# Fewer, fuller matrix products around an attention and expert kernel: bias, gate, fold and class sums

**Profiler page.** The page is one execution under the profiler, slowest core; times in us unless marked ns, Lnnn a source line. Parts: engine busy times, 40 slices in busy tenths (PEclk is TensorE's granted clock), DMA queues, the critical chain, the costliest instruction groups (busy, mean ns, idle before and its releaser), DMA issues.

```text
span 290.8 us, 6121 instructions
## 1 busy us (share of the span) xinstructions
PE 265.0 (91%) x2509; PEld 125.2 (43%) x2509; DVE 190.0 (65%) x363; ACT 189.0 (65%) x224; POOL 120.8 (42%) x87
## 2 busy tenths in 40 slices
PE   0899999998999798897989999899999999999974
PEld 0754434345655465564766333233223322242424
DVE  3264577958887787778969677868762566292153
ACT  0113634659869778769987686876678567767710
POOL 1012520595895773985921323530732023340330
PEclk9999999999999799999999999999999999999996
DMA  7999991101000100000000000001000000001001
GB/s 163 276 329 341 273 197 31 38 2 37 2 2 2 37 2 2 0 2 3 2 2 2 1 2 0 0 2 37 0 2 0 20 19 2 0 1 38 0 2 36
DMA packets 18311, 13.90 MB, mean 48 GB/s; under 512 B 7884, under 2 KB 17486, under 8 KB 18284
## 3 DMA queue, kind: packets, MB, share of 16 engines
q1 hardware_dynamic: 13636, 9.06, 13.4%
q10 hardware_dynamic: 4648, 4.46, 5.5%
HBM read 11.68 MB, written 1.05 MB: 44 GB/s over the span
## 4 chain that ended last, share of the span: by engine, by line
PE 57%; DVE 17%; ACT 12%; DMA 5%; issue 5%; SPq 2%; POOL 2%; DVEq 0%; ACTq 0%; POOLq 0%
PE ps L1832 14%; PE ps L1812 7%; PE ps L1598 6%; DMA xs<-x_dram 5%; PE ps L1399 4%; PE ps L1617 4%; PE ps L1814 4%; ACT xs L644 3%; PE ps L1569 3%; ACT xs L659 3%; DVE xs L1190 2%; DVE mpart L968 2%; PE ps L1624 1%; DVE chosen L1045 1%; PE ps L1429 1%
## 5 line engine op out<-in xcount | busy, mean ns | idle before, releaser
L1339 POOL TENSOR_TENSOR xs<-xs 128x1024 f16<-128x1024 f32 x24 | 51.3, 2152 | 21.3 <-ACT xs L659 19.9
L1369 POOL TENSOR_TENSOR xs<-xs 128x1024 f32<-128x1024 f32 x11 | 26.1, 2368 | 49.5 <-DVE xs L1190 49.5
L718 ACT ACTIVATE xs<-ps,b_sb 128x1024 f32<-128x1024 f32 x32 | 33.9, 1111 | 15.3 <-PE ps L1815 15.3
L644 ACT ACTIVATE xs<-ps 128x1024 f16<-128x1024 f32 x32 | 33.2, 1037 | 6.9 <-PE ps L1598 6.6
L1190 DVE TENSOR_TENSOR xs<-ps,xs 128x512 f32<-128x512 f32 x30 | 19.3, 683 | 28.1 <-PE ps L1832 20.4
L968 DVE TENSOR_REDUCE mpart<-ps 128x1 f32<-128x512 f32 x48 | 31.5, 688 | 8.0 <-PE ps L1569 7.9
L1812 PE MATMUL ps<-FA,WA 128*128 128x512 f16 x128 | 33.3, 381 | 1.7 <-ACT xs L659 1.3
L659 ACT ACTIVATE xs<-ps 128x1024 f32<-128x1024 f32 x32 | 33.2, 1038 | 1.9 <-POOL xs L1339 1.9
L1399 PE MATMUL ps<-xs,G 128*64 128x512 f32 (+1 forms) x160 | 33.0, 544 | 1.1 <-DVE G L783 0.9
L1832 PE MATMUL ps<-xs,w_sb 128*64 128x512 f32 x128 | 30.8, 602 | 0.7 <-DVE xs L1190 0.7
L718 ACT ACTIVATE QA<-ps,b_sb 128x1024 f32<-128x1024 f32 x16 | 16.9, 1110 | 11.3 <-PE ps L1815 11.3
(11 more groups left out here) (237 smaller groups left out, 534.9 us busy)
## 6 DMA issues: line engine op xcount, KB each, us to landing
xs<-x_dram ACTq DMA_DIRECT2D x3, 1024.0 KB, 16.4
xs<-x_dram SPq DMA_DIRECT2D x3, 1024.0 KB, 19.2
w1f<-w_dram SPq DMA_DIRECT2D x2, 512.0 KB, 16.1
out_dram<-h_tok SPq DMA_DIRECT2D x3, 256.0 KB
wf_sb<-wf_dram SPq DMA_DIRECT2D x1, 630.0 KB
xs<-x_dram SPq DMA_DIRECT2D x1, 576.0 KB, 9.4
xs<-x_dram ACTq DMA_DIRECT2D x1, 576.0 KB, 10.8
KA<-ktab_dram SPq DMA_DIRECT2D x4, 128.0 KB, 12.0
```

The source lines that it names most:

```text
L644: nc.scalar.activation(Phi[:, t % PART_RING, :], banks(2 * (t % 2), 2), ACT.Exp).then_inc(phi_done, 1)
L718: nc.scalar.activation(hid(x), banks(2 * (x % 2), 2), ACT.Gelu, bias=b1_sb[:, n:n + 1], scale=1.0 / WSCALE).then_inc(gelu_done, 1)
L1339: nc.gpsimd.tensor_tensor(Plo[:, t % PART_RING, :], P32[:, t % P_RING, :], Phi[:, t % PART_RING, :], ALU.subtract).then_inc(plo_done, 1)
```

**Starting point.**

- time, median of 3 runs (lowest to highest): 290.68 us (290.27 to 293.06)
- the profiled execution's own time; its span: 292.63 us; 290.8 us
- busy share: PE, DVE, ACT, POOL: 91%, 65%, 65%, 42%
- chain that ended last: PE, DVE, ACT, DMA, issue: 57%, 17%, 12%, 5%, 5%
- granted TensorE clock, mean: 0.986

**Reference program.**

```python
# x: (4, 64, 128, 64); D = 64; 1024 tokens and one class token for each of 4 batches; E = 8 experts, H = 256
h = tok(x, W)                                     # DFT of patches, then one linear map to 64
h = concat([cls_tok, h], axis=1)
n = layernorm(h)
Q, K, V = n @ Wq.T + bq, n @ Wk.T + bk, n @ Wv.T + bv
h = h + softmax(Q @ K.T / 8 + bias(beta)) @ V     # bias: cosines of the distance, periods 24 and 720
n = layernorm(h)
g = n @ Wg + bg                                   # the gate: 8 logits
w = softmax of the two largest of g, 0 elsewhere
h = h + sum_e w[e] * (gelu(n @ W1[e] + b1[e]) @ W2[e] + b2[e])
```

**Change tried.** Projections: the bias stands in rows 64 to 127 of the low weights, and the low product takes `xB`, a copy of the high half of `xT` with ones below it. Gate: the two parts of the weights lie side by side as 16 columns, and VectorE adds the two halves in one more step. Fold: the low part of `b2` lies in rows 16 to 23 beside the high part, and the expert weights stand twice in `wcur`. Class sums: V is the stationary operand and the probabilities are the moving one, two products for each tile where there were three; VectorE adds the two parts, and one product turns the result. The expert weights of batch 0 are now finished before the class token's sum is divided.

```diff
+        xB = FA[:, 0:SEQ]
+            sp.wait_ge(b2_lo, 1)
+            for g in range(2):
+                for h in range(2):
+                    at = 64 * h + 32 * g
+                    sp.dma_start(B2A[at + 16:at + 16 + E, h, :], B2B[at:at + E, h, :]).then_inc(b2_moved, 16)
...
-            nc.scalar.activation(bias16[:, :], bp_sb[:, :], ACT.Copy, scale=WSCALE).then_inc(proj_w_hi, 1)
+            nc.scalar.activation(WPl[64:128, :], bp_sb[64:128, :], ACT.Copy, scale=WSCALE).then_inc(proj_w_hi, 1)
...
+            def take_again(k, n):
+                dve.wait_ge(xT_copied, k + 1)
+                nc.vector.tensor_copy(xB[0:64, 0:n], xT[0:64, 0:n]).then_inc(xB_copied, 1)
+            take_again(0, CROWS)
...
             split_low(0)
+            take_again(1, SEQ)
             pad(2)
...
-            for i in range(1, 4):
+            for i in range(1, 3):
                 first_maxima(i)
+            take_again(2, SEQ)
+            first_maxima(3)
...
             all_maxima(0)
+            take_again(3, SEQ)
...
             for b in range(B - 1):
+                if b == 1:
+                    take_again(B, SEQ)
...
# gate_ranks: one more step, so all later steps are numbered one higher
-                step(q, 1, nc.vector.scalar_tensor_tensor(lg, ps[:, gate_bank(q), 0:E * n].rearrange("p (t e) -> p t e", e=E), 1.0 / WSCALE,
+                by_part = ps[:, gate_bank(q), 0:2 * E * n].rearrange("p (t g e) -> p g t e", g=2, e=E)
+                step(q, 1, nc.vector.scalar_tensor_tensor(lg, by_part[:, 0], 1.0 / WSCALE,
                                                           bg_sb[:, :].unsqueeze(1).broadcast_to([128, n, E]), ALU.mult, ALU.add))
+                step(q, 2, nc.vector.scalar_tensor_tensor(lg, by_part[:, 1], 1.0 / WSCALE, lg, ALU.mult, ALU.add))
...
# gate_weights
-                nc.vector.tensor_copy(wcur[:, s, 0, 0:E], weights[:, s, :]).then_inc(w_ready, 1)
+                twice = weights[:, s, :].unsqueeze(2).broadcast_to([128, n, 2, E])
+                part = [wcur[:, s, g, :].rearrange("p t (r e) -> p t r e", r=2)[:, :, :, 0:E] for g in range(2)]
+                nc.vector.tensor_copy(part[0], twice).then_inc(w_ready, 1)
...
+            dve.wait_ge(cq_cols, 1)
+            nc.vector.tensor_reduce(Pzsum[:, :], ps[0:D + 1, 7, 0:2 * B].rearrange("p (b g) -> p b g", g=2), AX_X, ALU.add).then_inc(cq_summed, 1)
+            gate_weights(0)
             dve.wait_ge(cq_acc, 1)
             nc.vector.reciprocal(rcls[:, :], ps[0:B, 7, D:D + 1]).then_inc(cq_recip, 1)
             dve.wait_ge(cq_recip, 1)
             nc.vector.scalar_tensor_tensor(mine, ps[0:B, 7, 0:D], rcls[:, :], mine, ALU.mult, ALU.add).then_inc(cq_added, 1)
-            gate_weights(0)
...
# project_queries_keys
-                    to = ps[:, 6 + c // 512, 0:m]
-                    nc.tensor.matmul(to, WPh[:, 0:2 * D], xT[:, c:c + m], start=True, stop=False)
-                    nc.tensor.matmul(to, WPl[:, 0:2 * D], xT[:, c:c + m], start=False, stop=False)
-                    last = nc.tensor.matmul(to, bias16[:, 0:2 * D], ones16[:, 0:m], start=False, stop=True)
+                    nc.tensor.matmul(ps[:, 6 + c // 512, 0:m], WPh[:, 0:2 * D], xT[:, c:c + m], start=True, stop=False)
+                pe.wait_ge(xB_copied, k + 1)
+                for c in range(0, n, 512):
+                    m = min(512, n - c)
+                    last = nc.tensor.matmul(ps[:, 6 + c // 512, 0:m], WPl[:, 0:2 * D], xB[:, c:c + m], start=False, stop=True)
...
# project_values
-                    nc.tensor.matmul(to, xT[:, i * 128:i * 128 + rows], WPl[:, 2 * D:3 * D], start=False, stop=False)
-                    last = nc.tensor.matmul(to, ones16[:, 0:rows], bias16[:, 2 * D:3 * D], start=False, stop=True)
+                    last = nc.tensor.matmul(to, xB[:, i * 128:i * 128 + rows], WPl[:, 2 * D:3 * D], start=False, stop=True)
...
# gate
-                    for g, W in enumerate((GA, GB)):
-                        last = nc.tensor.matmul(ps[:, gate_bank(q), at:at + E], FA[:, 128 * i:128 * i + 128], W[:, :], start=(g == 0), stop=(g == 1))
+                    last = nc.tensor.matmul(ps[:, gate_bank(q), at:at + 2 * E], FA[:, 128 * i:128 * i + 128], GW[:, :, :].rearrange("p g e -> p (g e)"), start=True, stop=True)
...
# class_sums, and class_turn
-                    for g, (PX, VX) in enumerate(((Pzh, Vh), (Pzh, Vl), (Pzl, Vh))):
-                        nc.tensor.matmul(ps[0:B, 7, 0:D + 1], PX[:, at:at + B], VX[:, u, :], start=(u == 0 and g == 0), stop=False)
-                nc.tensor.matmul(ps[0:B, 7, 0:D + 1], Pzc[:, :], Vc[0:1, :], start=False, stop=True).then_inc(cq_acc, 1)
+                    at = 2 * (u // TILES)
+                    nc.tensor.matmul(ps[0:D + 1, 7, at:at + 2], Vh[:, u, :], Pz[:, :, u], start=(u == 0), stop=False, skip_group_check=True)
+                    nc.tensor.matmul(ps[0:D + 1, 7, at:at + 1], Vl[:, u, :], Pz[:, 0, u:u + 1], start=False, stop=False, skip_group_check=True)
+                nc.tensor.matmul(ps[0:D + 1, 7, 0:2 * B:2], Vc[0:1, :], Pzc[:, :], start=False, stop=True, skip_group_check=True).then_inc(cq_cols, 1)
+            def class_turn():
+                pe.wait_ge(cq_summed, 1)
+                nc.tensor.matmul(ps[0:B, 7, 0:D + 1], Pzsum[:, :], ident32[0:D + 1, 0:D + 1], start=True, stop=True).then_inc(cq_acc, 1)
...
# fold_sum
-                    nc.tensor.matmul(to, weights_of_tile(b, i), B2A[:, i // 4, :], start=False, stop=False)
-                    last = nc.tensor.matmul(to, weights_of_tile(b, i), B2B[:, i // 4, :], start=False, stop=True)
+                    last = nc.tensor.matmul(to, weights_of_tile(b, i), B2A[:, i // 4, :], start=False, stop=True)
...
# beside_first
                 elif u == 1:
-                    pe.wait_ge(cq_added, 1)
+                    class_turn()
                     transposed_weights(0)
                 elif u == 2:
+                    pe.wait_ge(cq_added, 1)
```

More of the change, by code:

```diff
@@ L40 @@
 QSCALE = D ** -0.5
-GATE_STEPS = 14
+GATE_STEPS = 15
 CROWS = 3 * TILES
@@ L127, in build @@
         Pz32 = sb("Pz32", [128, B * TILES])
-        Pzh = sb("Pzh", [128, B * 33], F16)
-        Pzl = sb("Pzl", [128, B * 33], F16)
+        Pz = sb("Pz", [128, 2, B * TILES], F16)
+        Pzsum = sb("Pzsum", [D + 1, B])
         Pzc = sb("Pzc", [1, B])
@@ L146, in build @@
         wgf = sb("wgf", [128, E])
-        GA = sb("GA", [128, E], F16)
-        GB = sb("GB", [128, E], F16)
+        GW = sb("GW", [128, 2, E], F16)
         bg_sb = sb("bg_sb", [128, E])
@@ L221, in build @@
         xT_copied = sem("xT_copied")
+        xB_copied = sem("xB_copied")
         qk_done = sem("qk_done")
@@ L263, in build @@
         cq_exp = sem("cq_exp")
+        cq_cols = sem("cq_cols")
+        cq_summed = sem("cq_summed")
         cq_acc = sem("cq_acc")
@@ L272, in build @@
         b2_lo = sem("b2_lo")
+        b2_moved = sem("b2_moved")
         n2_T = sem("n2_T")
@@ L460, in _ @@
             for g in range(2):
-                sp.dma_start(bp_sb[32 * g:32 * g + 1, 0:2 * D], wqk[D:D + 1, :]).then_inc(proj_w_landed, 16)
-                sp.dma_start(bp_sb[32 * g:32 * g + 1, 2 * D:3 * D], wv[D:D + 1, :]).then_inc(proj_w_landed, 16)
+                sp.dma_start(bp_sb[64 + 32 * g:64 + 32 * g + 1, 0:2 * D], wqk[D:D + 1, :]).then_inc(proj_w_landed, 16)
+                sp.dma_start(bp_sb[64 + 32 * g:64 + 32 * g + 1, 2 * D:3 * D], wv[D:D + 1, :]).then_inc(proj_w_landed, 16)
             for b in range(1, B):
@@ L608, in split_weights @@
                 act.wait_ge(gate_w_landed, 64)
-                nc.scalar.activation(GA[:, :], wgf[:, :], ACT.Copy, scale=WSCALE).then_inc(w1_hi, 1)
+                nc.scalar.activation(GW[:, 0, :], wgf[:, :], ACT.Copy, scale=WSCALE).then_inc(w1_hi, 1)
                 act.wait_ge(b2_landed, 64)
@@ L675, in class_exponentials @@
             def class_exponentials():
-                act.wait_ge(consts_set, 5)
                 act.wait_ge(cq_scored, 1)
                 nc.scalar.activation(Pz32[:, :], ps[:, 6, 0:B * TILES], ACT.Exp).then_inc(cq_exp, 1)
-                nc.scalar.activation(diagonal(Pzh), ps[:, 6, 0:B * TILES].rearrange("p (b t) -> p b t", b=B), ACT.Exp).then_inc(cq_exp, 1)
+                nc.scalar.activation(Pz[:, 0, :], ps[:, 6, 0:B * TILES], ACT.Exp).then_inc(cq_exp, 1)
                 nc.scalar.activation(Pzc[:, :], ps[0:1, 6, B * TILES:B * TILES + B], ACT.Exp).then_inc(cq_exp, 1)
@@ L822, in _ @@
             dve.wait_ge(proj_w_hi, 2)
-            nc.vector.scalar_tensor_tensor(WPl[:, :], wp_sb[:, :], WSCALE, WPh[:, :], ALU.mult, ALU.subtract).then_inc(proj_w_lo, 1)
-            nc.vector.scalar_tensor_tensor(bias16[32:64, :], bp_sb[32:64, :], WSCALE, bias16[32:64, :], ALU.mult, ALU.subtract).then_inc(proj_w_lo, 1)
+            nc.vector.scalar_tensor_tensor(WPl[0:64, :], wp_sb[0:64, :], WSCALE, WPh[0:64, :], ALU.mult, ALU.subtract).then_inc(proj_w_lo, 1)
```

(63 more changed lines are left out.)

6 lines of the change are left out of this document (removed).

**Estimate beforehand.** TensorE was taken to bound most of the kernel (busy 91% of the span, 57% of the chain). Savings of 0.9 + 3.0 less 0.9 and 0.6 gave 2.4 us, so 288.3 us, between 286.0 and 291.0.

**Effect.** Run time went up by 1.3%.

The changed kernel took 295.24 us (median of 4 runs, 294.36 to 296.26) against 290.70 us of the kernel before: a ratio of 1.0126, 95% interval 1.008 to 1.0172. It is slower by over 1%, and above the predicted range of 286.0 to 291.0 us. The profiled execution took 294.86 us, its span is 293.1 us (290.8 before). TensorE is busy 3.3 us less (261.7 for 265.0), and the span is 2.3 us longer. The medians differ by 4.5 us: the kernel before was profiled in one of its longer executions (292.63 us, mean clock 0.986), so the two profiles show about half of that.

What follows compares the result with a forecast made beforehand.

Steps and rivals of the forecast that it cites:

- half of the class sums' gain: Expert stage: half of what the class sums save becomes a wait for the expert weights of batch 0, 0.6 us lost.
- Narrow products: Class sums: 64 one-column products at 0.025 us each, plus a turn of about 0.2 us, save 1.3 us.
- Gate and fold: Expert stage: 32 gate products fewer are worth 0.8 us of TensorE, 32 fold products fewer 1.0 us.
- one more step of each gate: Expert stage: VectorE's added dependent step is on the chain for three gates, 0.3 us each, 0.9 us lost.
- the prediction's strongest rival: Expert stage paced by VectorE's gate and wider copies, maxima delayed: 292.5 us; slower by over 1% had chance 0.10.
- The projections: Projections: fewer TensorE products, the low one waiting for a copy, save 0.3 us in each of three batches, 0.9 us.
- the last batch: Projections of the last batch, in the attention stage with ScalarE's exponentials on the chain: nothing counted as saved.
- the price of a 512-column product: Projections: such a product costs the distance of two starts, 0.21 us; four batches lose two each, 1.7 us.
- TensorE's savings become idle time: Expert stage: the chain runs through TensorE's products except where VectorE's gate ends last; no separate size given.

**Why the prediction was wrong.**

**The main cause.** The new class sums save 0.83 us of TensorE and cost 3.05 us in two steps behind them (a step is the time from the start of one set of hidden layer products to the next): the step of the new turning product went from 3.60 to 5.51 us, and the step in which TensorE needs VectorE's first weighted output (term) of batch 0 from 3.93 to 5.07 us. With the new class sums alone in the kernel before, the expert stage took 119.79 us from its second to its last step (117.57 before, 119.95 with the whole change), and with all but them 117.84. Two things do it. One: after 64 products with one or two moving columns, TensorE's granted clock fell to half, in the profile 0.63 and 0.51 from 160 to 164 us, with the engine busy throughout. With 64 moving columns, in the same number of products and the same time, the clock stayed at 1.00 and the step of the turn took 4.15 us: in the profile the clock is 1.36 us of the loss. The other 0.55 us of that step stay at full clock; 0.20 of them is the turning product itself. Two: VectorE now divides the class token's sum between the expert weights of batch 0 and the variance of batch 1's norm, and its list waits 1.94 us for the turning product, which stands behind a whole step of hidden and output products. With the division moved behind the variance the step of the first term took 3.92 us again: this wait is 1.15 us at the half clock, and 1.04 at the full one, by the steps with 64 columns (5.07 and 4.03). With both cures the same stretch of the expert stage took 117.54 us, as in the kernel before, and the kernel 292.04 us, a ratio of 1.0029 (0.9998 to 1.0061), where the unaltered change, beside it, had 1.0078 (1.0045 to 1.0111). Over all runs the division's place is the part that the times confirm: at equal mean clock the changed kernel lies 1.4 us above the kernel before, and 0.25 us with the division moved. The half clock is shown by the profiles, behind the narrow class sums in four of four and at that place in none of the four without them; the times do not confirm its share, since with the division moved alone the kernel took 292.11 us, no more than with both cures. The changed kernel's mean clock over 13 runs, 0.984 for 0.993, is worth 1.8 us by an estimate of 2.0 us for each 0.01; how much of that lay behind the class sums stays open.

**The step that failed** is the one that turned half of the class sums' gain, 0.6 us, into a wait for the expert weights of batch 0, and counted the other half as won. It looked at the wrong waiter. VectorE finished the expert weights at 163.64 us, before TensorE took them at 165.47 without a wait; it was the division behind them that waited, and with it the norm of the next batch and the first term, for which TensorE waited 1.07 us. Instead of 0.7 us won, these steps lost 2.2 us (3.05 less 0.83). The prediction priced the new products by their distance and gave no thought to the work that stands between a product and its reader in TensorE's own list.

**Narrow products were priced too low.** Sixty-four one-column products of the class scores took 1.58 us, 0.025 each; the new class sums took 2.15 us, 0.033 each. The sum gave 1.3 us saved with the turning product counted in; 0.83 came without it, and about 0.6 with its 0.20 us. The Trainium skill, "TensorE: Matmul & The Clock Gate", section "Wait — 56ns, not 53.3ns?", has a floor of about 25 ns between starts: the class scores agree with it, the class sums with 65 stationary columns stay at 33 ns, and no run here shows why.

**The clock was not in the sum at all.** It was taken at full rate in the expert stage, as the trace before had it up to its last 5 us. The Trainium skill, same page, section "What's actually happening", knows two levels, 1.2 and 2.4 GHz; the stretches here agree (0.50 and 1.00, with shares between where the clock changes within a stretch). Where else half a clock came (near 95 to 102 us, near 146 us, at the end) differs between runs of all the kernels, and these runs do not settle why. It weighs as much as the rest: in the profile of the changed kernel the half clock behind the class scores, at 147 us, cost 1.68 us, about what the kernel before lost in its own profile near 100 us and at its end (0.57 and 0.99).

**Gate and fold: the products went, the time did not.** The forecast counted 1.7 us less of them in the expert stage and 0.9 us for one more step of each gate on the chain (its rows show two of the three such gates, at 177.62 and 239.79 us; the third was at 254.42). In batches 1 and 2 the step of fold and gate became 0.47 and 0.43 us shorter, and the step after it 0.46 us longer each time, because TensorE then waits for VectorE's logits, which are one dependent operation longer (its wait for them grew from 0.8 to 1.9 us). With the class sums put back and all else changed, the expert stage took 117.84 us, 0.27 more than before. This is the half of the prediction's strongest rival, a VectorE that paces the gate, that came true; its time of 292.5 us, for which no working was given, was still too low, as it knew neither the turn nor the clock.

**The projections won and lost.** By 61 us the changed kernel was 0.55 us ahead, where 0.6 was counted for two batches. At the last batch, counted as free, 0.32 us went again: the copy took 1.51 us beside GpSimd's subtraction and not 0.42, and ScalarE waited for the low product. So 0.23 us was left at 93 us, and the 0.9 us of the sum never stood together.

**What held:** the price of a 512-column product, 0.21 us, and the view that TensorE's savings become idle time where VectorE's gate ends last.

**What to carry to other kernels.**

Before a new intermediate is passed from one engine to another and back, write down what stands ahead of it in the list of each: a reader in an in-order list holds up all behind it, here 3.3 us of VectorE's list for a division of 0.15 us. Put the reader behind the work that others wait for. Products saved on the busiest engine are worth nothing at a place where it next waits for another engine; read the wait behind the place first, and look at the granted clock behind a run of very narrow products rather than at their busy time alone.

**What the runs showed of the hardware.**

- With TensorE busy 2.00 of 2.00 us, the granted clock went from 1.00 to 0.50 at the end of 64 products with one or two moving columns or within about 0.5 us behind them (four of four profiles), and did not with 64 columns (two of two) or with the old 96 products of 65 columns (two of two). Of the ten runs with narrow sums and a moved division two had a mean clock of 0.997; the profile with the wide operand had 0.997 with half clock at its end and nowhere else, so it need not come in every execution. Behind the 64 one-column class scores, at 147 us, it came in two of the profiles and not in the others.
- A product with two moving columns and one with 64 cost the same distance here: the step with the class sums took 4.42 us with either.
- A VectorE copy of 64x1024 float16 took 0.42 us alone and 0.67, 0.68 and 1.51 us beside GpSimd. Each of these three ended 0.28 to 0.29 us after the GpSimd instruction that ran when it started: 33.87 after 33.59 us, 62.75 after 62.46, 92.70 after 92.41. The Trainium skill, "SBUF — State Buffer", section "Who interferes with whom", says that a VectorE copy in a two-port mode and GpSimd take turns at one pair of ports, each for a whole instruction; the trace agrees.
